# In the second graph step, the product of z and h is formed by GpSimd between its gathers, not by VectorE

**Profile.** The page is one execution under the profiler, slowest core; times in us unless marked ns, Lnnn a source line. Parts: engine busy times, 40 slices in busy tenths (PEclk is TensorE's granted clock), DMA queues, the critical chain, the costliest instruction groups (busy, mean ns, idle before and its releaser), DMA issues. The chain is left out here.

```text
span 3086.1 us, 63576 instructions
## 1 busy us (share of the span) xinstructions
PE 2912.7 (94%) x14995; PEld 2180.1 (71%) x15190; DVE 2697.6 (87%) x6069; ACT 2316.2 (75%) x4363; POOL 2186.3 (71%) x2606
## 2 busy tenths in 40 slices
PE   4999999999999999999979999979999799999996
PEld 3777777777777777777757777757777666666674
DVE  5898999989898989899869999969999778888886
ACT  3888888888888888888867777757777556666664
POOL 4777777777777777777757777635545268888885
PEclk9999999999999999999989999989999999999998
DMA  3454444444444434443435666635555444444442
GB/s 72 109 141 113 130 125 127 122 131 124 119 137 110 137 117 128 125 129 123 130 109 149 167 169 168 168 112 167 166 170 168 142 120 126 141 126 135 131 134 78
DMA packets 366638, 408.50 MB, mean 132 GB/s; under 512 B 55067, under 2 KB 237889, under 8 KB 366422
## 3 DMA queue, kind: packets, MB, share of 16 engines
q1 hardware_dynamic: 316374, 332.96, 34.6%
q0 software_dynamic: 50176, 74.63, 12.4%
HBM read 216.99 MB, written 193.15 MB: 133 GB/s over the span
## 5 line engine op out<-in xcount | busy, mean ns | idle before, releaser
L1188 POOL DMA_INDIRECT g<-table,at_all x588 | 628.8, 1069 | 388.1 <-issue 171.1
L125 PE MATMUL bank<-h,wt 128*128 128x512 f32 x882 | 410.7, 593 | 0.2 <-DMA h<-state 0.2
L1363 DVE COPY_PREDICATED msg<-mask,bank 128x512 f32<-128x512 uint8 x441 | 323.9, 734 | 31.8 <-DVE msg L1363 12.6
L1258 ACT ACTIVATE bank<-bank,bs 128x512 f32<-128x512 f32 x441 | 275.2, 661 | 63.7 <-PE bank L133 60.5
L703 DVE SCALAR_TENSOR_TENSOR bank<-bank,bs,r 128x512 f32<-128x512 f32 x294 | 219.7, 747 | 82.3 <-ACT r L559 81.6
L503 POOL DMA_INDIRECT where<-rows_all,last_all x196 | 213.4, 1089 | 107.5 <-issue 84.8
L125 PE MATMUL bank<-x1T,wt 128*128 128x512 f32 x588 | 272.1, 599 | 0.7 <-ACT x1T L554 0.7
L131 PE MATMUL bank<-g_hi,w_hi 128*128 128x512 f32 x588 | 250.6, 426 | 19.3 <-DVE g_lo L1351 13.9
L497 POOL DMA_INDIRECT xd<-x_rows,dst_all x196 | 214.9, 1096 | 70.8 <-issue 70.8
L160 PE MATMUL bank<-wt,h 128*128 128x128 f32 x1568 | 254.6, 275 | 3.3 <-DVE h L732 0.8
L564 ACT ACTIVATE z<-bank,brz 128x512 f32<-128x512 f32 x294 | 201.2, 684 | 60.0 <-PE bank L125 51.9
(11 more groups left out here) (157 smaller groups left out, 8791.1 us busy)
## 6 DMA issues: line engine op xcount, KB each, us to landing
table<-hr SPq DMA_DIRECT2D x196, 256.0 KB, 2.9
h<-state SPq DMA_DIRECT2D x147, 256.0 KB
mask<-mask_d SPq DMA_DIRECT2D x147, 192.0 KB
xr<-x_rows SPq DMA_DIRECT2D x98, 256.0 KB, 4.0
table<-x1r SPq DMA_DIRECT2D x98, 256.0 KB
out_rows<-or SPq DMA_DIRECT2D x98, 256.0 KB, 2.9
state<-new_h SPq DMA_DIRECT2D x98, 256.0 KB, 2.3
table<-hrow SPq DMA_DIRECT2D x98, 256.0 KB, 2.4
```

Source lines behind the costliest of these rows:

```text
L125: return nc.tensor.matmul(o, w(name, rows), operand, start=first, stop=last)
L1188: nc.gpsimd.indirect_dma_start(out=g[u][:, c, :], out_offset=None, in_=tables[s][:, :], in_offset=bass.IndirectOffsetOnAxis(ap=column(at_a ...
L1258: nc.scalar.activation(to[:, :], bank[:, :], ACT.Identity, bias=b(f"et{kind}")).then_inc(e_ready, 1)
L1363: nc.vector.copy_predicated(msg[t.par][:, :], mask[t.par][:, kind - 1, :], spare(f"t{kind}", t)[:, :]).then_inc(laid, 1)
```

**Starting point.**

| what | value |
|---|---|
| median of three runs | 3084.08 us (3080.79 to 3086.1) |
| profiled execution: its time, its span | 3088.18 us, 3086.1 us |
| busy over the span: TensorE, VectorE, ScalarE, GpSimd | 94%, 87%, 75%, 71% |
| busy in 2200 to 2400 us (inside edge step 1) | TensorE 199.17 us, VectorE 195.88 us, ScalarE 155.11 us, GpSimd 101.75 us |
| gathers of `g`, all steps | 588 (4 in each of 49 tiles of 3 steps), mean 1069 ns |
| GpSimd's longest wait in 2200 to 2400 us | 72.9 us, for the transpose of `g` on TensorE |

**Computes.**

```python
h = features
for _ in range(3):
    t = einsum('nd,kod->kno', h, W_et) + b_et[:, None, :]
    msg = t[etypes, src]
    a = segment_sum(msg, dst, num_segments=n_nodes)
    # gru_cell(a, h):
    r = sigmoid(a @ W_ir.T + b_ir + h @ W_hr.T + b_hr)
    z = sigmoid(a @ W_iz.T + b_iz + h @ W_hz.T + b_hz)
    n = tanh(a @ W_in.T + b_in + r * (h @ W_hn.T + b_hn))
    h = (1.0 - z) * n + z * h          # z * h is the product moved here
```

**Change tried.** GpSimd gets a function that waits for z and for the loaded h of tile p, multiplies them and announces the product. In edge step 1 it is called in each round after the gathers of tile n and before those of tile a, and VectorE's call is left out. Steps 0 and 2 are as they were.

```diff
+KEPT_BY_POOL = 1
...
+                        def keep(t):
+                            if t is not None:
+                                pool.wait_ge(h_loaded[t.par], 16 * (half0[t.par] + t.half + 1))
+                                pool.wait_ge(z_ready, n0 + t.n + 1)
+                                freed(pool, h_ready, n0 + t.n)
+                                nc.gpsimd.tensor_tensor(zh_[:, :], z_[t.par][:, :], h[t.par][:, :], ALU.mult).then_inc(zh_ready, 1)
+
                         def edge_round(o, p, i, n, a):
                             gather(n, 0, first=False)
                             gather(n, 2, first=False)
+                            if s == KEPT_BY_POOL:
+                                keep(p)
                             find(a, 2)
                             gather(a, 3, first=True)
                             find(a, 3)
...
                             low_h(i)
-                            keep(p)
+                            if s != KEPT_BY_POOL:
+                                keep(p)
                             m(p)
```

**Forecast.** The prediction took a loop through one round of edge step 1 as the bound: parts summing to 13.5 us, taken as 13.2 us, so 5.0 us more in each of 46 rounds, +230 us, giving 3315 us, range 3235 to 3395.

**After the run.** The edit cost 11.6% of the run time.

The changed kernel takes 3443.2 us in the median (3435.88 to 3446.96) beside 3085.09 us for the kernel before on the same chip: ratio 1.1157, 95% interval 1.1143 to 1.117, 358 us more. The forecast was 3315 us with a range up to 3395 us; the direction was right, the size was not.

A forecast was written before the change was run, and what follows sets the result against it.

The forecast's parts named there:

- A round of 8.2 us, full on VectorE and TensorE, with GpSimd half idle: Edge step 1 before the change: 8.18 us between transposes, VectorE and TensorE almost full, GpSimd's gathers nearly two rounds ahead.
- A loop through one round that 46 rounds pay for: Edge step 1: transpose, z, GpSimd product, four gathers, landing, transpose take 13.2 us, 5.0 us more per round, +230 us.
- From the transpose to the end of z 3.59 us: First part of the loop in edge step 1, read from a round of the kernel before: 3.59 us.
- towards 3400 us: Risk in edge step 1: a low granted clock in TensorE's new gaps lengthens the loop and carries the time towards 3400 us.
- The product, taken as 1.0 us with 0.3 us after it: GpSimd's product in the loop: estimated 1.0 us, VectorE's 0.69 us as floor, plus 0.3 us of issue after it.
- Three spacings of gathers: GpSimd's four gathers behind the product in the loop: three spacings of 1.30 us, 3.9 us.
- The landing: Loop's last part, fourth gather's start to transpose: 4.71 us at the stage's beginning, perhaps quicker in a running pipeline.
- The reason given for going below 4.71 us: Twelve gathers were queued together at the stage's beginning, so landing may be quicker later; the loop was taken as 13.2 us.
- VectorE's relief: Edge step 1: the change takes 0.69 us off VectorE per round; if gathers stay far enough ahead, 3050 us at best.

**Why the prediction was right on the direction and wrong on the size.**

**The main cause.** GpSimd works through its list in order, and the change puts a wait for z (of tile k-1) ahead of the four gathers of a later tile (k+2). TensorE transposes those at the start of the next round, ahead of the products that make the next z. That closes a loop through a single round: transpose, z, product on GpSimd, four gathers, their landing, transpose. With all products still on GpSimd but each one round later in its list, so that those gathers no longer stand behind it, the kernel took 3111.8 us instead of 3443.2 us, with 3086.4 us for the kernel before: 331 of the 357 us are due to this order. With VectorE forming the product and GpSimd only waiting for z at that place, it took 3339.4 us, so the wait alone costs 253 us. With two gathers instead of four behind the product it took 3153.8 us. The last two times are of one run each.

**A round of 8.2 us, full on VectorE and TensorE, with GpSimd half idle: right.** 46 rounds averaged 8.20 us before, with TensorE busy 199 and VectorE 196 of 200 us and GpSimd 102. GpSimd's idle half was slack between gathers, not freedom to wait for something late.

**A loop through one round that 46 rounds pay for: right, but each paid 7.6 us and not the 5.0 us forecast.** The 46 rounds grew from 8.20 to 15.83 us on average, together 351 us, which is the whole difference of the two profiled executions (347.7 us). The forecast had 13.2 us for a round.

**"From the transpose to the end of z 3.59 us": this is the step that failed.** It was read from a round in which TensorE never paused. In the changed kernel this part took 5.41 us on average over the 46 rounds, and 5.78 us in the round from 2413.86 to 2429.80 us, because TensorE, after 5.5 us without work, did its next products at the lower level (0.63 us where it is 0.39 to 0.40 us). With twenty products of constants added in each round, which kept TensorE busy during the wait, the same part took 3.58 us on average and the kernel 3357.7 us: 85.5 us less, and inside the forecast range of 3235 to 3395 us. The prediction named this risk and even its size ("towards 3400 us"; 46 x (5.41 - 3.59) = 84 us on top of 3315 us is 3399 us), but left it out of the sum and ended the range below it. The Trainium skill, TensorE: Matmul & The Clock Gate, "What's actually happening", says that the gate passes half of the pulses (1.2 GHz) when the array has been idle and all (2.4 GHz) when it has been busy; the granted clock of 0.82 in 2200 to 2400 us, against 1.00 before, agrees.

**The product, taken as 1.0 us with 0.3 us after it: too small by 0.3 us, with 0.14 us of hand-over from ScalarE left out.** From its start to the first gather's start 1.57 us passed in that round (2421.35 - 2419.78), 1.62 us on average. In part its span is a wait for VectorE. In that round VectorE's split of h ends at 2420.04 us and the product at 2421.20 us, 1.16 us later. By the Trainium skill, GPSIMD Engine Reference, section 3.1, a two-input product costs GpSimd about 2.6 cycles per element, an estimate of 1.1 us for these 512 elements. The gap of 1.16 us is close to it.

**Three spacings of gathers, from the start of the first to the start of the fourth, taken as 3.9 us: nearly right, 4.22 us.** The first gather behind the product took 1.32 us instead of 1.00 us.

**The landing, taken as 4.4 us from the fourth gather's start to the transpose (4.71 us where the stage began): right,** 4.23 us in that round, 4.43 us on average. The parts of that round add up to 5.78 + 0.14 + 1.57 + 4.22 + 4.23 = 15.94 us. On average over the 46 rounds they are 5.41 + 0.14 + 1.62 + 4.23 + 4.43 = 15.83 us against the forecast 3.59 + 1.3 + 3.9 + 4.4 = 13.2 us. Of the 2.6 us between them the clock is 1.8 us, or 84 us in the kernel; the product with its hand-over and the spacings are the other 0.8 us, or about 37 us, and carry the time from 3399 us to 3436 us, that of the profiled execution. The reason given for going below 4.71 us, twelve gathers queued together at the stage's start, was weak: only seven of them had begun when the transpose started at 2040.89 us.

**VectorE's relief: no gain, and not only because it was off the path.** The prediction put the most that the missing product could bring at 34 us. With the product one round later in GpSimd's list, so that the loop no longer held, VectorE was the fullest engine again (195 of 200 us), and the kernel was still 25 us slower than before (3111.8 against 3086.4 us). VectorE's split of h, which reads two tiles in SBUF, took 1.72 us instead of 0.67 us while GpSimd's product ran, 1.05 us more, where the missing product gave 0.60 us. The Trainium skill, SBUF — State Buffer, "Who interferes with whom", says that an instruction of VectorE with two SBUF inputs contends with one of GpSimd that reads SBUF, over a shared port pair that is an exclusive lock. The trace agrees: the split ended 0.55 us after the product, while an instruction of VectorE with one input in PSUM ran beside the product in 0.70 us.

**What to carry to other kernels.**

Before work with a late input is put on an in-order engine, list what stands behind it in that engine's list and by when it is needed: an engine with half its time idle can still be the one whose order must not wait. Where a new wait opens a gap on TensorE like the 5.5 us here, price its work after the gap at the lower clock level too, not only with durations of a stretch in which it never paused; with gaps of 1.1 us, where two gathers stood behind the product, the granted clock stayed at 1.00. And before a product is moved from VectorE to GpSimd, look at which instructions of VectorE it will run beside: here it held up one that reads two tiles in SBUF, and that cost more than the move gave.

**What the runs showed that was not expected.**

- Work added on TensorE made the kernel faster: twenty products per round, 85.5 us less, with the granted clock at 1.00 instead of 0.82 in 2200 to 2400 us.
- Where GpSimd's product had begun first, VectorE's split of h (two inputs in SBUF) waited it out, 1.72 us instead of 0.67 us; where the split had begun first, the product ended 1.16 us after it. An instruction of VectorE with one input in PSUM kept its 0.70 us beside the product.
- Gathered rows were ready for the transpose 4.2 us after the start of the last of four gathers issued in a row behind the product, and 2.8 us after the start of the second gather where only two stood behind the product. No run here says where the 1.4 us go; a backlog of the earlier gathers would look like this.
